# A transformer block on one core: the order of the start, its warm-up matmuls and one load's queue are changed

## What was changed

The load of x's second tile goes from ScalarE's queue to the second place on the sync queue. The warm-up matmuls read a tile of ones, made first thing by VectorE, instead of a bf16 identity made by GpSimd; three and three stand where five stood at the start, and those behind the late turn (five) become four ahead of it. The largest entry of w3d and the powers that come from it are worked out sooner. The constants' spreading matmul goes behind the product of wv and wo, the bound of that product ahead of it. The second half's averages and variance come ahead of the distance sums. On ScalarE the weight tile w1[3] goes behind the second half's values, and the y squares are no longer split around h's high part.

```diff
+            sp.dma_start(x_in[:, 1:HT, :], tokens(x, 0)[:, 1:HT, :]).then_inc(tile_loaded[1], 16)
             sp.dma_start(wo_rows[:, :, :], ...).then_inc(wo_loaded, 16)
...
-            pool.wait_ge(ident_made, 1)
-            nc.gpsimd.tensor_copy(identb[:, :], ident[:, :]).then_inc(ident_made, 1)
...
-            act.dma_start(x_in[:, 1:HT, :], tokens(x, 0)[:, 1:HT, :]).then_inc(tile_loaded[1], 16)
...
             w1_tile(1)
-            w1_tile(3)
             first_squares(1, 0)
             v_hi(0, 2, late_v_banks)
             v_hi(0, 3, late_v_banks)
-            first_squares(1, 1, slice(0, HT))
+            w1_tile(3)
             first_h_hi(0)
-            first_squares(1, 1, slice(HT, NT))
+            first_squares(1, 1)
             first_relu_hi(0, 0)
...
+            nc.vector.memset(warm[:, :], 1.0).then_inc(warm_made, 1)
...
+            dve.wait_ge(w3d_loaded, 16)
+            nc.vector.tensor_reduce(largest_w3d[:, :], ...).then_inc(largest_found, 1)
             for t in range(HT):
                 dve.wait_ge(tile_loaded[t], 16)
                 nc.vector.bn_stats(stats1[:, t, :], x_in[:, t, :]).then_inc(stats1_done, 1)
             first_ln1_average(0)
             first_ln1_average(1)
             first_ln1_var(0)
-            dve.wait_ge(w3d_loaded, 16)
-            nc.vector.tensor_reduce(largest_w3d[:, :], ...).then_inc(largest_found, 1)
+            bound_of(1)
+            power_down(1)
+            power_up(1)
+            power_scales(1)
             normalize1_early()
...
             ln1_stats(0, range(HT, NT))
+            first_ln1_average(2)
+            first_ln1_average(3)
+            first_ln1_var(1)
             first_sum_zx()
             bound_of(0)
-            first_ln1_average(2)
             power_down(0)
-            first_ln1_average(3)
             power_up(0)
-            first_ln1_var(1)
             power_scales(0)
...
-            pe.wait_ge(ident_made, 2)
-            keep_warm(fbank[0], 5)
+            pe.wait_ge(warm_made, 1)
+            keep_warm(fbank[0], 3)
             pe.wait_ge(ones_made, 1)
             pe.wait_ge(largest_found, 1)
             sum_bounds(coord_bank[2], largest_w3d[:, :], ND * COORDS)
+            keep_warm(fbank[0], 3)
...
-            pe.wait_ge(rows_loaded, 4 * 16)
-            nc.tensor.matmul(fbank[2][:, D:D + COORDS + 3], ones[0:1, :], constant_row[:, :], ...)
...
             pe.wait_ge(wv_loaded, 16)
-            wvo_part(0, 0)
             pe.wait_ge(largest_found, 4)
             sum_bounds(mbank[0], largest_product[:, :], P)
+            wvo_part(0, 0)
             wvo_part(0, 1)
-            pe.wait_ge(small_made, 2)
             wvo_part(1, 0)
             wvo_part(1, 1)
+            pe.wait_ge(rows_loaded, 4 * 16)
+            nc.tensor.matmul(mbank[1][:, 0:COORDS + 3], ones[0:1, :], constant_row[:, :], ...)
...
             values(0, 0, D)
+            pe.wait_ge(small_made, 2)
             values(0, 1, D)
+            keep_warm(coord_bank[0], 4)
             pe.wait_ge(xn1_late_done, HT)
             pe.wait_ge(squares_done, NS_OPS // 2)
             late_turn_xn1()
-            keep_warm(coord_bank[0], 5)
             pe.wait_ge(probs_done, 1)
```

More of the change, by code:

```diff
@@ L107, in block_kernel @@
         ident = sb("ident", [P, P], F32)
-        identb = sb("identb", [P, P], BF16)
+        warm = sb("warm", [P, SEQ], BF16)
         causal = sb("causal", [P, P], F32)
@@ L202, in block_kernel @@
         ident_made = sem("ident_made")
+        warm_made = sem("warm_made")
         causal_made = sem("causal_made")
@@ L1293, in _ @@
             nc.vector.memset(v[:, 0, :, D:D + 1], 1.0).then_inc(bank_free, FBANKS)
+            dve.wait_ge(w3d_loaded, 16)
+            nc.vector.tensor_reduce(largest_w3d[:, :], small_rows[0:ND * COORDS, :], AX_X, ALU.max,
+                                    apply_absolute_value=True).then_inc(largest_found, 1)
             for t in range(HT):
@@ L1299, in _ @@
             first_ln1_var(0)
-            dve.wait_ge(w3d_loaded, 16)
-            nc.vector.tensor_reduce(largest_w3d[:, :], small_rows[0:ND * COORDS, :], AX_X, ALU.max,
-                                    apply_absolute_value=True).then_inc(largest_found, 1)
+            bound_of(1)
+            power_down(1)
+            power_up(1)
+            power_scales(1)
             normalize1_early()
@@ L1305, in _ @@
             dve.wait_ge(small_turned, 1)
[L1306 to L1310, removed]
+            nc.vector.tensor_copy(small_cols[:, 0:SMALL], mbank[1][:, 0:SMALL]).then_inc(small_made, 1)
             dve.wait_ge(powers_known, 2)
@@ L1326, in _ @@
             first_xn1_lo()
[L1327 to L1330, removed]
             first_pos_neg(0)
-            dve.wait_ge(signs_made, 1)
-            nc.vector.tensor_scalar(signs[:, :], signs[:, :], -1.0, None, ALU.add).then_inc(signs_made, 1)
             dve.wait_ge(wo_t_made, ND)
@@ L1352, in _ @@
             wvo_lo(1)
-            dve.wait_ge(wvo_summed, ND + 1)
-            dve.wait_ge(bo_loaded, 16)
-            nc.vector.tensor_tensor(v_bias[:, :], fbank[0][:, D:2 * D], bo_wide[:, :], ALU.add).then_inc(v_bias_made, 1)
+            dve.wait_ge(small_turned, 2)
+            nc.vector.tensor_copy(small_cols[:, SMALL:], mbank[1][:, 0:COORDS + 3]).then_inc(small_made, 1)
+            dve.wait_ge(small_made, 2)
+            nc.vector.tensor_scalar(signs[:, :], scales[:, 0:2], 0.0, 2.0, ALU.is_ge, ALU.mult).then_inc(signs_made, 1)
+            dve.wait_ge(signs_made, 1)
+            nc.vector.tensor_scalar(signs[:, :], signs[:, :], -1.0, None, ALU.add).then_inc(signs_made, 1)
             dve.wait_ge(signs_made, 2)
@@ L1364, in _ @@
                 .then_inc(factors_made, 1)
+            dve.wait_ge(wvo_summed, ND + 1)
+            dve.wait_ge(bo_loaded, 16)
+            nc.vector.tensor_tensor(v_bias[:, :], fbank[0][:, D:2 * D], bo_wide[:, :], ALU.add).then_inc(v_bias_made, 1)
             code_w0()
@@ L1742, in keep_warm @@
             def keep_warm(bank, times):
-                wide = identb[:, :].rearrange("p (a n) -> p a n", a=1).to_broadcast([P, SEQ // P, P])
                 for _ in range(times):
-                    nc.tensor.matmul(bank[:, :].rearrange("p (a n) -> p a n", n=P), identb[:, :], wide,
-                                     start=True, stop=True)
+                    nc.tensor.matmul(bank[:, :], warm[:, 0:P], warm[:, :], start=True, stop=True)
             def wvo_part(c, j):
@@ L1762, in _ @@
             sum_bounds(coord_bank[2], largest_w3d[:, :], ND * COORDS)
+            keep_warm(fbank[0], 3)
+            pe.wait_ge(ident_made, 1)
             pe.wait_ge(w3d_loaded, 16)
             pe.wait_ge(bv_loaded, 16)
-            nc.tensor.transpose(coord_bank[2][:, P:P + ND * (COORDS + 1)], small_rows[:, :],
+            nc.tensor.transpose(mbank[1][:, 0:ND * (COORDS + 1)], small_rows[:, :],
                                 ident[0:ND * (COORDS + 1), 0:ND * (COORDS + 1)]).then_inc(small_turned, 1)
@@ L1769, in _ @@
             first_turn_xn1()
+            pe.wait_ge(small_made, 1)
             pe.wait_ge(wo_loaded, 16)
@@ L1776, in _ @@
                 last.then_inc(wo_turned, 1)
-            pe.wait_ge(rows_loaded, 4 * 16)
-            nc.tensor.matmul(fbank[2][:, D:D + COORDS + 3], ones[0:1, :], constant_row[:, :], start=True, stop=True)\
-                .then_inc(small_turned, 1)
             pe.wait_ge(w3d_made, 2)
@@ L1785, in _ @@
             pe.wait_ge(wv_loaded, 16)
-            wvo_part(0, 0)
             pe.wait_ge(largest_found, 4)
             sum_bounds(mbank[0], largest_product[:, :], P)
+            wvo_part(0, 0)
             wvo_part(0, 1)
-            pe.wait_ge(small_made, 2)
             wvo_part(1, 0)
             wvo_part(1, 1)
+            pe.wait_ge(rows_loaded, 4 * 16)
+            nc.tensor.matmul(mbank[1][:, 0:COORDS + 3], ones[0:1, :], constant_row[:, :], start=True, stop=True)\
+                .then_inc(small_turned, 1)
             pe.wait_ge(bv_spread, ND)
```

## The program it belongs to

```python
def attention(x):                                # x: layernorm of the input, (8, 512, 256)
    V = (x @ wv.T + bv)                          # in 16 heads
    pos = x @ w3d.T + b3d                        # three coordinates for each token
    scores = -pairwise_l2(pos) / 4               # the same for all heads, causal
    return softmax(scores) @ V @ wo.T + bo

def ffn(x):                                      # x: layernorm of the block's middle
    h = concatenate([x, -x], axis=-1)
    h = 2 * relu(s0 * (h @ sign(k0)))            # 512 -> 1024, k: booleans
    h = 2 * relu(s1 * (h @ sign(k1)))            # 1024 -> 1024
    return s2 * (h @ sign(k2))                   # 1024 -> 256

x = x + attention(layernorm(x))
x = x + ffn(layernorm(x))
```

## Baseline

| | before |
|---|---|
| time, median of three runs (lowest, highest) | 413.54 us (413.38, 414.83) |
| the profiled execution's own time | 415.19 us |
| its span in the profile | 413.4 us |
| TensorE matmuls busy | 405.5 us, 98% of the span |
| VectorE busy | 289.5 us, 70% |
| ScalarE busy | 207.6 us, 50% |
| GpSimd busy | 68.2 us, 16% |
| chain that ended last, share of TensorE | 93% |

### One profiled run, no edit

How to read it: one execution, slowest core, us unless ns; L and a number is a source line. 1 busy time by engine, 2 the same in 40 slices (tenths; PEclk the granted TensorE clock), 3 DMA queues, 4 the chain that set the end, 5 groups by cost and what they waited for, 6 DMA issues and landing times.

```text
span 413.4 us, 7204 instructions
## 1 busy us (share of the span) xinstructions
PE 405.5 (98%) x2539; PEld 247.4 (60%) x2539; DVE 289.5 (70%) x681; ACT 207.6 (50%) x340; POOL 68.2 (16%) x103
## 2 busy tenths in 40 slices
PE   7899999999999999999999999999999999999997
PEld 4677888854458445664457545574456644574446
DVE  5688996979875888658965798747895684644222
ACT  3798479258622792248812595226922576123110
POOL 2683321300130020300221020300203001000000
PEclk9999999999999999999999999999999999999999
DMA  7320632131224504063035313054042130041001
GB/s 217 106 74 17 167 124 55 51 102 52 56 48 128 153 0 101 17 120 143 0 101 127 102 51 101 1 127 152 0 101 65 25 140 2 0 105 51 0 2 51
DMA packets 47019, 31.36 MB, mean 76 GB/s; under 512 B 30608, under 2 KB 45080, under 8 KB 47000
## 3 DMA queue, kind: packets, MB, share of 16 engines
q1 hardware_dynamic: 46832, 30.98, 27.0%
q10 hardware_dynamic: 168, 0.14, 0.1%
HBM read 16.39 MB, written 4.24 MB: 50 GB/s over the span
## 4 chain that ended last, share of the span: by engine, by line
PE 93%; DVE 2%; POOL 2%; issue 1%; DMA 1%; ACT 0%; DVEq 0%; POOLq 0%
PE fbank L1707 58%; PE fbank L1731 12%; PE fbank L1639 7%; PE mbank L1679 6%; PE mbank L1573 4%; PE fbank L1662 2%; PE fbank L1595 1%; PE fbank L1573 1%; PE mbank L1607 1%; DMA x_in<-L_attn_x_dram 1%; POOL w L491 1%; PE fbank L1752 1%; DVE xn L930 1%; POOL xn L463 0%; PE fbank L1747 0%
## 5 line engine op out<-in xcount | busy, mean ns | idle before, releaser
L1707 PE MATMUL fbank<-r,w 128*128 128x512 f16 x896 | 196.5, 379 | 0.0
L1707 PEld LDWEIGHTS fbank<-r,w 128*128 128x128 f16 x896 | 87.7, 98 | 103.2
L737 ACT ACTIVATE r<-fbank 128x512 f16<-128x512 f32 x112 | 66.4, 594 | 114.1 <-PE fbank L1707 114.1
L1216 DVE SCALAR_TENSOR_TENSOR r<-fbank,r 128x512 f16<-128x512 f32 x112 | 76.7, 689 | 51.8 <-ACT r L737 51.8
L1731 PE MATMUL fbank<-w,r 128*128 128x256 f16 x448 | 52.6, 273 | 0.1
L1707 PE MATMUL fbank<-h_t,w 128*128 128x512 f16 x224 | 49.5, 379 | 0.0
L1731 PEld LDWEIGHTS fbank<-w,r 128*128 128x128 f16 x448 | 43.3, 98 | 8.1 <-DVE r L1216 1.7
L695 ACT ACTIVATE square<-coords_wide,pos_neg 128x128 f32<-128x128 f32 (+3 forms) x56 | 36.5, 728 | 6.0 <-DMA coords_wide<-coords_dram 6.0
L499 POOL TENSOR_TENSOR dist<-dist,causal 128x128 f32<-128x128 f32 x28 | 11.9, 457 | 163.7 <-ACT dist L701 163.7
L1707 PEld LDWEIGHTS fbank<-h_t,w 128*128 128x128 f16 x224 | 21.8, 98 | 25.1 <-DVE h_t L1172 0.2
L1639 PE MATMUL fbank<-r,w 128*128 128x256 f16 x256 | 29.5, 273 | 0.1
(11 more groups left out here) (163 smaller groups left out, 433.5 us busy)
## 6 DMA issues: line engine op xcount, KB each, us to landing
coords_wide<-coords_dram SPq DMA_DIRECT2D x7, 768.0 KB, 5.1
x_keep<-L_attn_x_dram SPq DMA_DIRECT2D x8, 512.0 KB, 3.7
x_cur<-x_new SPq DMA_DIRECT2D x8, 512.0 KB, 2.9
out_dram<-y SPq DMA_DIRECT2D x15, 256.0 KB, 2.6
x_in<-L_attn_x_dram SPq DMA_DIRECT2D x7, 512.0 KB, 4.1
k_bits<-L_ffn_k_dram SPq DMA_DIRECT2D x3, 512.0 KB, 7.6
wo_rows<-L_attn_wo_dram SPq DMA_DIRECT2D x1, 256.0 KB, 3.1
wv_rows<-L_attn_wv_dram SPq DMA_DIRECT2D x1, 256.0 KB, 4.2
```

The costliest lines, as they stand in the source:

```text
L737: nc.scalar.activation(r[:, 0, use % NF, :], fbank[use % FBANKS][:, :], ACT.Relu)\
L1216: nc.vector.scalar_tensor_tensor(out=r[:, 1, use % NF, :], in0=fbank[use % FBANKS][:, :], scalar=0.0, in1=r[:, 0, use % NF, :], op0=ALU.ma ...
L1707: last = nc.tensor.matmul(fbank[use % FBANKS][:, :], weights[:, k, m * P:(m + 1) * P], moving, start=(k == 0 and part == 0), stop=(k == k_ ...
```

## A guess before measuring

The prediction took the start's small dependent steps, up to about 43 us, to set when TensorE's dense part begins. Terms 0.4 + 0.7 + 0.9 - 0.4 = 1.6 us gave 411.9 us, between 410.2 and 413.5.

## Timing with the edit

New time over old: 0.9951, so close to no change.

| | before | after |
|---|---|---|
| median, 12 executions each | 414.52 us | 412.76 us |
| lowest to highest | 413.30 to 415.75 us | 412.56 to 413.19 us |
| ratio of the times | | 0.9951, 95% interval 0.9937 to 0.9964 |
| the profiled execution's own time | 415.19 us | 412.68 us |
| its span | 413.4 us | 410.9 us |

The change is 1.76 us faster by the medians, and its executions agree far better with each other. The quotient of the two medians is 0.9958; the ratio of the table, here and in the experiments, is not that quotient and can differ from it by 0.0014. The profiles differ by 2.5 us, since the one of before fell on one of its longer executions (415.19 us).

What follows compares the result with a forecast made beforehand.

Steps and rivals of the forecast that it cites:

- The constants' matmul ahead of the positions: At the start, the positions wait for the constants' spreading matmul (0.59 us from 7.96); moving it away gives about 0.4 us.
- The bound ahead of the product: Before `wvo`: bound's matmul ahead of the product's first matmul cuts ScalarE's 0.88 us idle time; 0.7 us counted for the values.
- The late stage: Before the first attention: second half's normalization some 3 us sooner, five warmings no longer ahead of the attention matmul; gives 0.9 us.
- ScalarE's moved weight tile and squares: On ScalarE: a weight tile (1.2 us) ahead of h's turn and four squares ahead of the first relu cost 0.4 us.
- The bonus: First matmul group: warmings starting 1 us sooner may bring the fast level ahead of it, worth another 1 to 2 us.
- The way to slower: First hidden layer: without warmings behind the turn the clock falls, 32 matmuls cost 3.2 us more, about 415; slower 0.08.

## Afterwards

### Why the prediction held on the time, and where its steps failed

**The main cause.** The kernel before loses time at the start because TensorE's clock rises late, and in the changed kernel it rises early. In the profile of before (415.19 us) the 18 coordinate matmuls take 4.00 us, 222 ns each, the level of 1.2 GHz; the first fp32 matmul of the product of wv and wo takes another 0.85 us, and only then comes the bound that all scaling of `wvo` waits for. After the change the 18 take 2.12 us, 118 ns each, the level of 2.4 GHz. From the matmuls of the first positions to `wvo`'s high part it is 4.55 us instead of 6.23. These 1.68 us are the largest share of the 2.5 us between the profiles; 0.47 come from positions that start sooner and 0.35 behind `wvo`. The 1.68 us are the clock's and not the new order's: in four profiled executions of kernels with the old order of the product, whose 18 matmuls took 2.12 to 2.13 us, the same stretch lasts 4.55 to 4.59 us. The Trainium skill, page "TensorE: Matmul & The Clock Gate", section "What's actually happening", says that the slow level is the default and activity releases it; the trace agrees, with 222 ns at first and 118 to 122 ns later for the same matmul.

By the times, most executions of the kernel before have the late clock: beside the experiments 66 of its 80 took 414.7 to 416.4 us (long) and 14 took 413.2 to 414.2 (short), while the changed kernel's twelve lie within 412.56 to 413.19. That long means late is inferred: the one profiled long execution had the slow matmuls, all profiled executions of 412.6 to 413.7 us with warmings had the fast ones, and without its warmings the kernel before took 414.37 to 415.52 us, never short.

**Which part of the change did it.** The product's order alone (its bound ahead of its first matmul, the constants' matmul and the signs behind it), put into the kernel before, took 413.17 us beside 415.31, ratio 0.9962 where the whole change has 0.9951; the intervals overlap. The other parts alone moved nothing that can be measured: the early bound of w3d with x's second tile on the sync queue 0.9993, the late stage (the second half's averages and variance sooner, four warmings ahead of the late turn instead of five behind it) 0.9995, warmings on a tile of ones 1.0011. No run has ScalarE's two moves alone. The product's order acts on the long executions: seven of its twelve took 413.00 to 413.20 us and the other five 413.74 to 414.33, below every long one. The share of short ones alone would not tell, as five of the twelve executions of before in the comparison with the changed kernel took 413.30 to 414.09 us. Of what it moves, only the constants' matmul (0.59 us) stood on TensorE's list ahead of the 18; that its absence there brings the early clock is not shown.

Without any warmings at the start, so at a late clock, the kernel before took 414.79 us and the changed one 413.48; with an early clock it is some 413.5 (two profiled executions of the old order, 413.39 and 413.66) against 412.76. So the moves together pay at either clock, and halve what a late clock costs, from 1.3 to 0.7 us. Of the 0.71 us between the short execution of 413.39 us and the changed kernel's profile none has arisen by the start of `wvo` (12.57 us in both) and 0.19 by the second attention; 0.28 is a wait of TensorE for VectorE at 81 us; where the rest arises stays open.

**The total came near: 411.9 forecast, 412.76 measured, a gain of 1.6 against 1.76 us.** That the gains agree is luck. The base was another: of the three times of before, median 413.54, two were of the short kind, while twelve have a median of 414.52. Against a short execution the gain is only some 0.7 us. The terms held worse than the total:

- *The constants' matmul ahead of the positions, 0.4 us.* Right in kind, somewhat too large: from the first turn (TensorE's transposes of the first half) to the positions it takes 2.08 us with the product's order alone and 2.36 with the late stage alone, both with the old warmings, so 0.28 us are saved. That the positions start 0.47 us sooner after the whole change (8.02 instead of 8.49) is in part the first turn, which starts 0.24 us sooner.
- *The bound ahead of the product, 0.7 us, as ScalarE stood idle for 0.88 us until the factors were known.* This step failed: it took the bound's place on TensorE's list for what ScalarE waits for. After the change ScalarE still stands idle for 0.79 us there. TensorE is done with the bound's matmul at 10.60 us, but VectorE sums the squares first and takes the bound up at 11.70, and with the old order and an early clock it does so at 11.70 too. Without warmings `wvo` starts 5.53 us behind the positions in the old order and 5.51 in the new. Only where the first matmul of the product is slow, as in the profile of before, VectorE waited for the bound's matmul, 0.62 us; by that row this is what the step could save in such an execution, an estimate.
- *The late stage, 0.9 us.* This step failed in its size. With this stage put back, the changed kernel took 412.98 us, 0.2 more; the stage alone in the kernel before had ratio 0.9995. I took the five warmings behind the late turn for the limit. With an early clock and the old order they are one: the first attention comes some 10.35 us behind the positions, and 10.17 with the late stage alone. But with the product's order alone it is 10.25 already, and with the whole change 10.23. There TensorE stands idle for 1.44 us ahead of the first attention and waits for VectorE's low part of the values, however soon the turn comes. GpSimd's bias now runs beside VectorE's low part of the probabilities, and both are longer than before: 2.56 instead of 1.41 us, 1.08 instead of 0.56.
- *ScalarE's moved weight tile and squares, 0.4 us lost.* Nothing was lost that shows: from the first attention to the first hidden layer it is 7.09 us as against 7.16 before, and from there to the last sum of distances 5.20 us (25.34 to 30.54) as against 5.17 (27.83 to 33.00).
- *The bonus, 1 to 2 us if warmings that start sooner bring the fast level ahead of the first group.* The fast level came, but not by those warmings: with seven of the old ones the changed kernel took 412.77 us, its group 2.12 us. The cause was wrong. The price is near what lies between the long and the short executions of before (415.3 and 413.5 us by their medians), but two of the three times that it was to come off were short already.
- *The way to slower, a clock that falls behind the late turn.* No profile showed it; the first hidden layer's 32 matmuls took 3.70 us, as before.

**What stays open.** Why the clock rises late in most executions of the kernel before, though it has seven warmings, and early in those of the changed kernel even with seven of the same. No single part removed the long executions wholly; the product's order left five of twelve at 413.74 to 414.33, and none of those was profiled. That their clock rose late is inferred from the kernels without warmings.

### What to carry to other kernels

Look at the durations of equal matmuls along the start: where they halve, the clock rose, and what stands on TensorE's list before that point costs double. Before a small matmul is put ahead of heavy ones, look at what the engine that reads it does first: here VectorE summed the squares first, and `wvo` started 4.55 us behind the positions with either order once the clock was early. Then see in the profile after whether the idle time is gone: ScalarE's 0.88 us became 0.79. And compare distributions, not one profile: the profiles lie 2.5 us apart, the medians 1.8.

### What the runs showed of the hardware that was not expected

- The granted clock reads 1.00 in the stretches read of both profiles, also where 256-column matmuls take 222 ns; here the level shows only in the durations of equal matmuls.
- When the clock rises differs between executions of nearly the same kernel. With the old order and its seven warmings the 18 coordinate matmuls took 2.12 and 2.13 us in the profiles of two variants (the early bound alone, the late stage alone), 4.00 in the one of before. The Trainium skill, "TensorE: Matmul & The Clock Gate", section "What's actually happening", says that the same kernel has more or fewer slow matmuls from run to run; the two kinds of times of before fit that, though no kernel was profiled in both kinds.
- Four profiles are of variants of the kernel before with the old product's order and warmings at the start (the early bound alone, the late stage alone, and warmings on a tile of ones alone, twice). All four fell on short executions, 413.16 to 413.66 us, though most of the other executions of these kernels were long. A single profiled execution need not be a typical one.
- VectorE's low part of the probabilities, an instruction with two SBUF inputs, took 1.08 us beside GpSimd's bias and 0.56 us where it ran nearly alone. The Trainium skill, "SBUF — State Buffer", section "SBUF: two separate sides", says that such an instruction and a GpSimd instruction that reads SBUF exclude each other from a shared port pair; the trace agrees, 2.56 instead of 1.41 us for two biases on the other side.
